# Latent attention in a six-stage decoder kernel: a per-batch loop with its own weight folding, replaced by one unrolled pipeline of 64 heads

## What was changed

- The latent weights get buffers that live from the first layer normalization on. Their nine loads are issued there, after stage 1 of 6 (before: after stage 3), on the same queue on which the next stage then issues its weights.
- The fold for the keys is done in two halves, in the layer normalizations after stages 2 and 3, ahead of their transposes; the fold for `wvo` inside the low-rank experts.
- The loop over batches is unrolled, without barriers. 16 slots hold the next batch's query work (8 projections, 8 groups of four transposes); each head takes one. The output projection of a batch is spread over heads 6 to 13 of the next.
- The inverse of the sums is taken per head, and GpSimd multiplies the exponentials by it ahead of their transposes.
- In `attend` the latents (64 columns) become the stationary operand and the transposed p the moving one (128 columns); the two heads of a pair write the upper and lower 64 partitions. The result is in the layout of the projection: the 16 transposes per batch are gone.
- The copies of x, keys and latents at the start of each batch are gone.

```diff
+            if fold:
+                fold[0].fold_keys(pe, ps, fold[1])
...
+                fold[0].scale_keys(act, ps, fold[1])
...
+            latent.fold_values(pe, ps)
...
+            latent.copy_values(act, ps)
...
+    def fold_keys(self, pe, ps, k):
+        pe.wait_ge(self.w_in, 16 * len(self.loads))
+        for hd in range(H):
+            last = pe.matmul(ps[:, 4 + hd // (H // 2), (hd % (H // 2)) * LORA:(hd % (H // 2) + 1) * LORA],
+                             self.wqn[:, hd, k * P:(k + 1) * P], self.wkt[:, hd, :], start=True, stop=True)
+            if hd % (H // 2) == H // 2 - 1:
+                last.then_inc(self.fold_mm, 1)
+    def scale_keys(self, act, ps, k):
+        for hh in range(2):
+            act.wait_ge(self.fold_mm, 2 * k + hh + 1)
+            act.mul(self.wq[:, k, 0, hh * 512:(hh + 1) * 512], ps[:, 4 + hh, :], QKD ** -0.5).then_inc(self.folded_a, 1)
+    def fold_values(self, pe, ps):
+        pe.wait_ge(self.w_in, 16 * len(self.loads))
+        for j in range(4):
+            if j >= 2:
+                pe.wait_ge(self.folded_v, j - 1)
+            for pair in (2 * j, 2 * j + 1):
+                for u in range(2):
+                    last = pe.matmul(ps[u * LORA:(u + 1) * LORA, 6 + j % 2, (pair % 2) * D:(pair % 2 + 1) * D],
+                                     self.wvt[:, 2 * pair + u, :], self.wo[:, 2 * pair + u, :], start=True, stop=True)
+            last.then_inc(self.vo_mm, 1)
+    def copy_values(self, act, ps):
+        for j in range(4):
+            act.wait_ge(self.vo_mm, j + 1)
+            act.copy(self.wvo[:, 2 * j:2 * j + 2, :].rearrange("p a n -> p (a n)"), ps[:, 6 + j % 2, :]
+                     ).then_inc(self.folded_v, 1)
...
+        SBANK, TBANK, QBANK, OBANK, YBANK = [0, 1], [2, 3], [6, 7], 4, 5
+        QUERY = [(c, j) for c in range(CH) for j in (2, 3, 0, 1)]
+        TURN = [(c, quarter) for quarter in range(4) for c in range(CH)]
+        N_Q, N_T = len(QUERY), len(TURN)
+        SLOTS = N_Q + N_T
+        N_ABS, N_ROPE = 2 * CH, 4 * 2 * CH
+        COLS = (slice(0, P), slice(P, TR))
...
+            def rotate(b, q):
+                if b == B or q >= N_Q or QUERY[q][1] < 2:
+                    return
+                c, j = QUERY[q]
+                heads = slice((j - 2) * PAIRS, (j - 1) * PAIRS)
+                pool.wait_ge(rope_mul, rotated(b, q))
+                pool.tensor_tensor(qc[:, c, heads, LORA:LORA + HR], r4[:, j - 2, 0, :, :], r4[:, j - 2, 1, :, :],
+                                   ALU.subtract).then_inc(rope_done, 1)
+                pool.tensor_tensor(qc[:, c, heads, LORA + HR:], r4[:, j - 2, 2, :, :], r4[:, j - 2, 3, :, :],
+                                   ALU.add).then_inc(rope_done, 1)
+            def normalize(g):
+                pool.wait_ge(inv_done, g + 1)
+                for ch, cols in enumerate(COLS):
+                    pool.tensor_scalar(pexp[:, g % DEEP, cols], pexp[:, g % DEEP, cols], sums[:, g % DEEP, ch:ch + 1], None,
+                                       ALU.mult).then_inc(pn_done, 1)
+            for q in range(N_Q):
+                rotate(0, q)
+            for g in range(HEADS):
+                normalize(g)
+                b, n = divmod(g, H)
+                rotate(b + 1, n)
...
+            def slot(b, n):
+                if b == B:
+                    return
+                if n < N_Q:
+                    c, j = QUERY[n]
+                    if j < 2:
+                        act.wait_ge(q_mm, b * N_Q + n + 1)
+                        act.copy(qc[:, c, j * PAIRS:(j + 1) * PAIRS, 0:LORA],
+                                 ps[:, QBANK[n % 2], :].rearrange("p (h n) -> p h n", n=LORA)).then_inc(qa_done, 1)
+                else:
+                    c, quarter = TURN[n - N_Q]
+                    act.wait_ge(qt_mm, b * N_T + n - N_Q + 1)
+                    act.copy(qt[:, b % 2, 4 * quarter:4 * quarter + 4, c * P:(c + 1) * P],
+                             ps[:, QBANK[n % 2], :].rearrange("p (h n) -> p h n", h=4)).then_inc(qt_done, 1)
+            def exponents(g):
+                for c, cols in enumerate(COLS):
+                    act.wait_ge(s_done, g * CH + c + 1)
+                    if g >= DEEP:
+                        act.wait_ge(p_mm, g - DEEP + 1)
+                    act.activation(pexp[:, g % DEEP, cols], ns[:, g % DEEP, cols], ACT.Exp, scale=-1.0,
+                                   bias=nmx[:, g % DEEP, c:c + 1], accum_out=sums[:, g % DEEP, c:c + 1]
+                                   ).then_inc(e_done, 1)
+            def turned(g):
+                act.wait_ge(p_mm, g + 1)
+                if g >= DEEP:
+                    act.wait_ge(o_mm, (g - DEEP) // 2 + 1)
+                act.copy(pt[:, g % DEEP, :], ps[:, TBANK[g % 2], 0:TR]).then_inc(p_done, 1)
+            for n in range(SLOTS):
+                slot(0, n)
+            for g in range(HEADS + 2):
+                b, n = divmod(g, H)
+                if g < HEADS:
+                    exponents(g)
+                if g >= 2:
+                    turned(g - 2)
+                if g < HEADS:
+                    slot(b + 1, n)
...
+            def slot(b, n):
+                if b == B:
+                    return
+                bank = QBANK[n % 2]
+                if n >= 2 or b:
+                    before, m = (b, n - 2) if n >= 2 else (b - 1, n - 2 + SLOTS)
+                    if m >= N_Q:
+                        pe.wait_ge(qt_done, before * N_T + m - N_Q + 1)
+                    elif QUERY[m][1] < 2:
+                        pe.wait_ge(qa_done, absorbed(before, m))
+                    else:
+                        pe.wait_ge(rope_mul, rotated(before, m))
+                if n < N_Q:
+                    c, j = QUERY[n]
+                    t = b * CH + c
+                    for k in range(KT):
+                        last = pe.matmul(ps[:, bank, :], x.feat[:, k, t * P:(t + 1) * P],
+                                         wq[:, k, j // 2, (j % 2) * 512:(j % 2 + 1) * 512], start=k == 0, stop=k == KT - 1)
+                    last.then_inc(q_mm, 1)
+                else:
+                    c, quarter = TURN[n - N_Q]
+                    if quarter == 0:
+                        pe.wait_ge(qa_done, (b * CH + c + 1) * 2)
+                        pe.wait_ge(rope_done, roped(b, c))
+                    for i in range(4):
+                        last = pe.transpose(ps[:, bank, i * P:(i + 1) * P], qc[:, c, 4 * quarter + i, :], ident)
+                    last.then_inc(qt_mm, 1)
+            def scores(g):
+                b, hd = divmod(g, H)
+                keys = kt_all[:, b * S:(b + 1) * S]
+                pe.wait_ge(qt_done, b * N_T + CH * (hd // 4 + 1))
+                if g >= 2:
+                    pe.wait_ge(s_done, (g - 1) * CH)
+                pe.matmul(ps[:, SBANK[g % 2], 0:P], qt[:, b % 2, hd, 0:P], keys[:, 0:P], start=True, stop=True)
+                pe.matmul(ps[:, SBANK[g % 2], P:TR], qt[:, b % 2, hd, P:S], keys, start=True, stop=True).then_inc(s_mm, 1)
+            def turn(g):
+                pe.wait_ge(pn_done, (g + 1) * CH)
+                if g >= 2:
+                    pe.wait_ge(p_done, g - 1)
+                for n in range(3):
+                    last = pe.transpose(ps[:, TBANK[g % 2], n * P:(n + 1) * P], pexp[:, g % DEEP, n * P:(n + 1) * P], ident)
+                last.then_inc(p_mm, 1)
+            def attend(p):
+                b = p // PAIRS
+                pe.wait_ge(p_done, 2 * p + 2)
+                if p >= 2:
+                    pe.wait_ge(ot_done, p // 2)
+                out = ps[:, OBANK, p % 2 * S:(p % 2 + 1) * S]
+                for keys, cols, first, last in ((0, slice(0, P), True, True), (1, slice(P, 2 * P), True, False),
+                                                (2, slice(P, 2 * P), False, True)):
+                        mm = pe.matmul(out[u * LORA:(u + 1) * LORA, cols], kc[:, b * CH + keys // 2, 0:LORA],
+                                       pt[:, (2 * p + u) % DEEP, keys * P:(keys + 1) * P], start=first, stop=last)
+                mm.then_inc(o_mm, 1)
+            def project(b, m):
+                c, pair = divmod(m, PAIRS)
+                if m == 0:
+                    pe.wait_ge(ot_done, (b + 1) * PAIRS // 2)
+                    if b:
+                        pe.wait_ge(y_done, b)
+                mm = pe.matmul(ps[:, YBANK, c * D:(c + 1) * D], ot[:, b % 2, pair, c * P:(c + 1) * P], wvo[:, pair, :],
+                               start=pair == 0, stop=pair == PAIRS - 1)
+                if m == CH * PAIRS - 1:
+                    mm.then_inc(y_mm, 1)
+            for n in range(N_Q):
+                slot(0, n)
+            pe.wait_ge(kvc, 11)
+                last = pe.transpose(ps[:, t // 4, (t % 4) * P:(t % 4 + 1) * P], kc[:, t, :], ident)
+            for n in range(N_Q, SLOTS):
+                slot(0, n)
+            pe.wait_ge(kt_done, 2)
+            for g in range(HEADS + 4):
+                b, n = divmod(g, H)
```

(122 more changed lines are left out.)

145 lines of the change are left out of this document (8 added, 137 removed).

## What the kernel has to compute

```python
# per batch of S=256 tokens; H=16, NOPE=128, ROPE=64, LORA=64, VDIM=128
q = x @ Wq                                # H heads of NOPE + ROPE
q_nope, q_rope = split(q); q_rope = apply_rope(q_rope)
kv = x @ Wkv_a                            # LORA + ROPE
c = rmsnorm(kv[..., :LORA]) * kv_norm_w
k_rope = apply_rope(kv[..., LORA:])       # shared by the heads
k_nope, v = split(c @ Wkv_b)              # per head, NOPE + VDIM
p = softmax(causal((q_nope @ k_nope.T + q_rope @ k_rope.T) * (NOPE + ROPE) ** -0.5))
y = concat_heads(p @ v) @ Wo
x = layernorm(x + y)
```

## Baseline

| what | before |
|---|---|
| time, median of 3 runs | 1755.43 us |
| the profiled execution: its time, its span | 1766.71 us, 1764.8 us |
| busy share: TensorE, VectorE, ScalarE, GpSimd | 88%, 63%, 49%, 19% |
| mean granted TensorE clock | 0.916 |
| block of the latent stage begins (GpSimd's memset) | 1229.23 us |
| first scores of batch 0 begin | 1298.37 us |
| last output projection of batch 0, of batch 3: residual added at | 1337.91 us, about 1538 us |
| TensorE idle ahead of the layer normalization's first transposes, after stages 2 and 3 | 5.20 us, 6.34 us |
| TensorE idle in the low-rank experts while VectorE picks experts | 5.76 us |

### Profiler output for the unedited kernel

The page is one execution under the profiler, slowest core; times in us unless marked ns, Lnnn a source line. Parts: engine busy times, 40 slices in busy tenths (PEclk is TensorE's granted clock), DMA queues, the critical chain, the costliest instruction groups (busy, mean ns, idle before and its releaser), DMA issues. The chain is left out here.

```text
span 1764.8 us, 32553 instructions
## 1 busy us (share of the span) xinstructions
PE 1560.8 (88%) x11226; PEld 1146.7 (65%) x11226; DVE 1116.6 (63%) x2648; ACT 868.7 (49%) x1914; POOL 333.4 (19%) x294
## 2 busy tenths in 40 slices
PE   6799999999999999999999998685698998888853
PEld 4576776776776776776677677364575775755543
DVE  4677887877877877887787784323232332466674
ACT  2665566565565656656557541211152553545531
POOL 3212321321321321321230221510011011040001
PEclk8899999999999999999999997797698999988886
DMA  3102102202201211211210210103100000110002
GB/s 95 51 17 65 52 17 62 65 6 59 65 25 41 65 39 27 65 48 18 65 50 15 65 18 8 36 8 119 41 1 0 0 0 0 51 36 1 1 1 74
DMA packets 125035, 65.03 MB, mean 37 GB/s; under 512 B 107168, under 2 KB 112416, under 8 KB 122176
## 3 DMA queue, kind: packets, MB, share of 16 engines
q1 hardware_dynamic: 89888, 61.33, 11.7%
q10 hardware_dynamic: 35104, 3.15, 1.5%
HBM read 56.98 MB, written 7.47 MB: 37 GB/s over the span
## 5 line engine op out<-in xcount | busy, mean ns | idle before, releaser
L942 DVE SCALAR_TENSOR_TENSOR d_act_t<-d_raw,d_taps,d_act_t 128x1024 f32<-128x1024 f32 x192 | 249.0, 1305 | 49.6 <-ACT d_act_t L490 45.0
L642 PE MATMUL d_ps<-x_feat,d_w 128*128 128x512 f32 x512 | 262.7, 650 | 1.0 <-DVE d_g_rows L916 1.0
L462 POOL TENSOR_TENSOR d_sqsum<-d_sqsum,d_sqo 128x512 f32<-128x512 f32 x64 | 81.5, 1274 | 436.6 <-ACT d_sqo L615 432.2
L642 PEld LDWEIGHTS d_ps<-x_feat,d_w 128*128 128x128 f32 x512 | 95.8, 200 | 96.2 <-issue 91.5
L687 PE MATMUL d_ps<-d_wo,d_dl 128*128 128x256 f32 x544 | 121.8, 382 | 8.1 <-ACT d_vtok L557 6.5
L431 POOL TENSOR_TENSOR d_e<-d_gb,d_future 128x512 f32<-128x512 f32 x64 | 93.6, 1491 | 181.4 <-DVE d_inv L998 163.8
L687 PEld LDWEIGHTS d_ps<-d_wo,d_dl 128*128 128x128 f32 x544 | 102.0, 190 | 34.3 <-ACT d_vtok L557 18.9
L642 PE MATMUL d_ps<-x_feat,d_wz 128*128 128x512 f32 x256 | 118.6, 596 | 0.0
L562 ACT ACTIVATE d_sz<-d_ps 128x512 f32<-128x512 f32 x64 | 38.4, 656 | 149.6 <-PE d_ps L642 149.6
L487 ACT COPY d_raw<-d_ps 128x512 f32<-128x512 f32 x128 | 74.8, 585 | 75.5 <-PE d_ps L642 73.4
L557 ACT ACTIVATE d_vtok<-d_ps,d_srk 128x128 f32<-128x128 f32 x256 | 67.7, 415 | 63.8 <-issue 62.4
(11 more groups left out here) (294 smaller groups left out, 3440.7 us busy)
## 6 DMA issues: line engine op xcount, KB each, us to landing
d_gb<-d_rows SPq DMA_DIRECT2D x16, 1024.0 KB, 5.5
d_w<-in_w SPq DMA_DIRECT2D x16, 512.0 KB, 3.4
d_wo<-in_wout SPq DMA_DIRECT2D x17, 256.0 KB, 2.8
d_wz<-in_wz SPq DMA_DIRECT2D x16, 256.0 KB, 2.8
d_blocks_u<-d_inv SPq DMA_DIRECT2D x16, 256.0 KB, 2.0
d_nblk<-d_blocks_n SPq DMA_DIRECT2D x16, 128.0 KB, 2.0
d_u<-d_blocks_u SPq DMA_DIRECT2D x128, 16.0 KB, 2.0
m_wqn<-in_m_wqn SPq DMA_DIRECT2D x1, 2048.0 KB, 8.2
```

Of the source, the lines that this page charges most:

```text
L462: pool.tensor_tensor(sqsum[:, :, c, :], sqsum[:, :, c, :], sqo[:, g, :, :], ALU.add).then_inc(sq_added, 1)
L642: last = pe.matmul(out, weights[:, k, f * P:(f + 1) * P], x.feat[:, k, half * 512:(half + 1) * 512], start=k == 0, stop=k == KT - 1)
L942: dve.scalar_tensor_tensor(acc, raw[:, f, :, k:k + S], taps[:, f * TAPS + k:f * TAPS + k + 1], acc, ALU.mult, ALU.add).then_inc(conv_step, 1)
```

## Forecast, written ahead of the run

TensorE's work was taken to bound the first three batches, the longer chain the last. Latent-stage terms summed to 222 us, 87 less; with 8 and 4 us given back, net 75 us less: 1680 us, range 1650 to 1715.

## On the chip

Faster: a run takes 3.9% less time than it did.

The changed kernel took 1684.45 us, the median of 4 runs (1680.92 to 1702.97), against 1757.47 us of the kernel before (4 runs): ratio 0.9607, 95% interval 0.9533 to 0.9682. On another chip it took 1675.04 against 1751.33 us: ratio 0.9571, 0.9513 to 0.9629. It is 73 to 76 us faster.

What follows compares the result with a forecast made beforehand.

Steps and rivals of the forecast that it cites:

- latent stage: Span of 309 us before the change; the terms for its head, batches and tail were said to sum to 222 us, 87 less.
- head of the stage, up to the first scores: Start of the latent stage: folds and load wait leave, keys, queries and transposes of batch 0 remain, about 34 us.
- batches 0, 1, 2: Latent stage: each batch costs TensorE's work, 41 us for batch 0 and 49 for batches 1 and 2.
- last batch and tail: End of the latent stage: no query work, longer chain sets about 2.4 us a head, 38 us; then 11 us.
- given back: wait for the second stage's weights: Second stage: the early loads stand ahead of its weights, where TensorE already waits 7.1 us; plus 8 us.
- given back: folds in the layer normalizations and the experts: Key folds at low clock, 7 us each, don't fit the layer normalizations' idle 5 to 6 us; plus 4 us.
- the heads (24 said): TensorE's work on the heads of a batch in the latent stage, about 24 us.
- the overlap of the two halves of a pair: Heads of the latent stage: both halves may overlap as in value folding, where 32 passes of 256 columns took 3.7 us.
- the tail's price: Work that ends the latent stage after the last batch's 38 us, put at 11 us.
- the 1.1 to 1.4 forecast: GpSimd's time in us for a head's 384 columns, said to be under TensorE's 2.5 to 3.
- the strongest argument for a slower kernel: GpSimd multiplies slowly by inverses, say 5 us a head, 320 us for 64 heads, total about 1775; chance of slower 0.03.

## Looking back

### Why the prediction was right

It said 1680 us; 1684.45 us was measured, against 1757.47 us of the kernel before. The main cause of the outcome is the pipeline of 64 heads: it made the latent stage about 53 us shorter. With the loads and folds moved early but the old loop kept, the stage took 279.3 us, and with the whole change 226.4, against 308.0 before. The other way round, with the loads and folds moved back into the stage and the pipeline kept, it took 255.8 us. The early loads and folds took another 29 us out of the stage and gave 10 to 11 us back elsewhere; alone they made the kernel 0.8% faster (ratio 0.9918).

The sum, term by term:

| term | predicted us | measured us |
|---|---|---|
| head of the stage, up to the first scores | 34 | 25.8 |
| batches 0, 1, 2 | 41, 49, 49 | 43.3, 49.3, 49.3 |
| last batch and tail | 38 + 11 | 58.7 |
| latent stage | 222 | 226.4 |
| given back: wait for the second stage's weights | 8 | 8.6 more wait, stage 7.8 longer |
| given back: folds in the layer normalizations and the experts | 4 | 2.9 |

The mechanisms were right for the most part. That the total came within 5 us is partly luck: the head of the stage came out 8 us under its term, the last batch and the tail 10 us over theirs.

- The head of the stage was over-priced by 8 us. The prediction doesn't split its 34 us; they are 5 less than what the old head leaves once the wait and the folds are taken off (38.8 us). The trace after shows what went besides. The granted clock of the first 26 us is 1.00, where it was 0.73 over the old head, and the projections start 3.7 us into the stage and most of the key chain on VectorE runs beside them, where it stood ahead of them before. With the early loads and folds in the old loop the head took 40.5 us, so 15 of the pipeline's 53 us lie here.
- The middle batches came out right for the reason given: TensorE's own work sets them. It is busy for 48 of 49 us, and the work is the one summed up: 14.1 us of queries (13.7 said), 3.5 of transposes, 7.3 of projection (7.7 said, which the old trace shows at partly half clock), which leaves 24.4 for the heads (24 said). Against a batch of the old loop (66 us) about 7 us are idle time that is gone, 4.6 us are clock, about 2 us are the 16 transposes and 3.8 us the overlap of the two halves of a pair: twelve passes take 0.81 us, 0.40 us a head, where the six passes of a head took 0.64 us before, 0.107 us a pass. The Trainium skill, "TensorEngine Tiling (Array Packing)", section "Theoretical Speedup", gives up to 2x where a dimension of the matmul is 64 or less; this case shows 1.6x against the old form, and 1.3x between two orders of issue that both overlap (1.08 against 0.81 us).
- The last batch and the tail were mis-sized, by 10 us. With no query work left to fill the chain of mask, exponential, inverse and GpSimd, the heads start 2.6 us apart on average, where 2.4 was said; and behind the last scores another 19.8 us follow, not 11. The chain drains for 8.6 us (1430.4 to 1439.05), and the output projection behind it runs partly at half clock: 10.15 us. How long the clock stays low there differs between profiles of the same instructions, in which the projection took 7.17 to 10.15 us and the tail 17.0 to 19.8 us. So up to 3 of the 10 us are chance, and the step that failed is the tail's price.
- GpSimd needs 1.5 us for a head's scaling (96.3 us for 64 heads), somewhat more than the 1.1 to 1.4 forecast, and far from the 5 us that the strongest argument for a slower kernel put on it. The sum of that argument was also too low: 320 us for the heads on top of its own 34 and 11 us and the 12 given back make about 1820 us, not 1775. The scaling is under TensorE's pace in the middle: with it and the inverse left out, a middle batch is only 1.4 us shorter, the first batch 5.0, the last one 7.9 and the tail 2 to 5 us. That kernel as a whole was at 0.9448 of before, against 0.9571 with the scaling.
- The filling itself: with the query work of a batch done in one piece behind its heads, and nothing else changed, the stage took 25.5 us more. So about half of the pipeline's 53 us is the filling, with GpSimd's step in the chain. The rest lies in what the old loop had and that kernel hadn't: a head of the stage that was 15 us longer, barriers, the rotation's wait, transposes of the result, and stretches at half clock. The last are no small part: the clock rows of the four old batches (0.93, 0.91, 0.95 and 0.96 over 66, 67, 65 and 41 us) make up to 15 us of lost TensorE time. How the rest divides was not measured one by one.
- The give-back of 8 us was right, and so was its mechanism: 6.6 MB of early loads stand ahead of the second stage's on the same queue, and TensorE's wait there grew from 7.1 to 15.7 us; with the loads issued late again, that stage was back at 74.6 us (74.1 before, 81.9 with the whole change). The give-back of 4 us came out near, but not for its reason. The key folds cost almost nothing: the first ran at full clock (3.76 us) and hid, the second took 5.17 us and made its layer normalization 0.8 us longer. In their place stood a cost that the prediction put at nothing. In the low-rank experts ScalarE now copies the folded weights first, so its table load for the exponential (1.28 us), which used to run at the stage's start, comes when VectorE already waits: that wait is 2.52 us, before it was 0.28. The Trainium skill, "ScalarE: Activation LUTs", section "What ACT_TABLE_LOAD costs", gives about 1283 ns for the load, and the trace agrees; the drain of about 1380 ns that it adds to it doesn't show here, where ScalarE's last copy ends at 1194.42 us, the load starts at 1194.43 and the exponential at 1195.73.

### What to carry to other kernels

Spreading the next round's independent work over a chain of waits is worth what the chain leaves idle (here 8.7 us of 58 per round), and it also hides later additions to the chain; but a longer chain shows up in full in the first and the last round, so price those apart from the middle. Loads issued early delay the loads behind them on their queue (here by 8.6 us), so look at who shares it; whether issuing them behind the next stage's loads makes them free was not tried. And when a fill-in task is given to an engine, check what it pushes back there, table loads included.

### What the runs showed of the hardware that had not been expected

The same code at the same place ran at different clocks. In the first stage, the same in all kernels, the line of projections has a mean of 650 ns in the profile of before and of 619 ns in the one after, for the same 512 passes:

```profile
L646 PE MATMUL d_ps<-x_feat,d_w 128*128 128x512 f32 x512 | 248.1, 619 | 1.0 <-DVE d_g_rows L920 1.0
```

In the profile of before:

```profile
L642 PE MATMUL d_ps<-x_feat,d_w 128*128 128x512 f32 x512 | 262.7, 650 | 1.0 <-DVE d_g_rows L916 1.0
```

The first layer normalization began anywhere from 1082.6 to 1105.7 us in the eight profiles. In the first 1080 us TensorE was at half clock for 96 and 92 us in the two latest, for 65 us in the two in the middle and for 38 to 51 us in the four earliest. That is a spread of 23 us that no kernel here caused; executions of one and the same kernel differ as much in whole (1680.92 to 1702.97 us of the changed kernel). It is as large as the effect of the early folds, and this is why single stages had to be compared.

TensorE's granted clock was 1.00 for more than 200 us on end wherever the filled pipeline kept it busy, through pauses of 1.4 us ahead of its transposes in the last batch, and it fell behind a pause of 2.1 us in the tail. The old loop, with gaps of 2.4 and 3.4 us in each batch, lay at 0.91 to 0.96.
